# Empty places of a gather queue point at a row of zeros, and the indirect transfers carry no bound

## What was changed

Both tables get one more row, filled with zeros by two small stores on the SyncE queue. The index of an empty place is cut to 4096, that row, by one more VectorE instruction per queue. The indirect transfers have no bound any more, so every place moves a row, and the clearing of `gathered` is gone. The first gather also waits for the two stores.

```diff
@@ def build
-    t0 = nc.dram_tensor("h0_rows", [N, F], f32, kind="Internal").ap()
-    t1 = nc.dram_tensor("h_rows", [N, ROW], f32, kind="Internal").ap()
+    t0 = nc.dram_tensor("h0_rows", [N + 1, F], f32, kind="Internal").ap()
+    t1 = nc.dram_tensor("h_rows", [N + 1, ROW], f32, kind="Internal").ap()
...
-        zrow = sb("zrow", [1, F])
+        zrow = sb("zrow", [1, ROW])
@@ sync
             sp.dma_start(a2[:, :], a).then_inc(w_in, 16)
+            sp.wait_ge(consts, 1)
+            sp.dma_start(t0[N:N + 1, :], zrow[:, 0:F]).then_inc(zrow_in, 16)
+            sp.dma_start(t1[N:N + 1, :], zrow[:, :]).then_inc(zrow_in, 16)
@@ gpsimd
             gp.sem_inc(consts, 1)
-            n = step(gp.memset(G[:, :, :], 0.0))
-            gp.wait_ge(pool, n)
...
             gp.wait_ge(t0_in, 16)
+            gp.wait_ge(zrow_in, 16 * 2)
@@ gather_chunk
                         bass.IndirectOffsetOnAxis(ap=idx[g][:, c * CH + e:c * CH + e + 1], axis=0),
-                        bounds_check=N - 1, oob_is_err=False).then_inc(gath[slot(n)], 16)
+                        ).then_inc(gath[slot(n)], 16)
@@ gather_ends
                         bass.IndirectOffsetOnAxis(ap=eidx[g][:, t:t + 1], axis=0),
-                        bounds_check=P * CAP[g], oob_is_err=False).then_inc(ends[l][tile // 4], 16)
+                        ).then_inc(ends[l][tile // 4], 16)
@@ queue_indices
                 done(v.tensor_tensor(idx[g][:, :], idx[g][:, :], pad[:, 0:cap], ALU.add))
+                done(v.tensor_scalar(idx[g][:, :], idx[g][:, :], float(N), None, ALU.min))
                 v.sem_inc(queue_ready, 1)
```

More of the change, by code:

```diff
@@ L238, in build @@
         out_v = out.rearrange("(t p) f -> p t f", p=P)
-        t0_v = t0.rearrange("(t p) f -> p t f", p=P)
-        t1_v = t1.rearrange("(t p) c -> p t c", p=P)
+        t0_v = t0[0:N, :].rearrange("(t p) f -> p t f", p=P)
+        t1_v = t1[0:N, :].rearrange("(t p) c -> p t c", p=P)
         NCH = [[-(-cap[g] // CH) for g in range(GROUPS)] for cap in (CAP, CAP1)]
@@ L292, in _ @@
             for g in range(GROUPS):
-                sp.dma_start(run[g][P * CAP[g]:P * CAP[g] + 1, :], zrow[:, :]).then_inc(zrow_in, 16)
+                sp.dma_start(run[g][P * CAP[g]:P * CAP[g] + 1, :], zrow[:, 0:F]).then_inc(zrow_in, 16)
             for n in range(BEHIND, L0CH):
@@ L401, in _ @@
                     if l == 0 and nth == 1:
-                        gp.wait_ge(zrow_in, 16 * GROUPS)
+                        gp.wait_ge(zrow_in, 16 * (GROUPS + 2))
                         gp.wait_ge(last_mask, 1)
```

## The program it belongs to

```python
h = jnp.maximum(_layernorm(x, axis=-1), 0.0)
# layer 0: for each node the maximum of h over its neighbours, zero without any
x = x + _L0_gnn_ref(h, adj)
h = jnp.maximum(_layernorm(x, axis=-1), 0.0)
# layer 1: graph attention
#   h = input @ W
#   e = leaky_relu((h @ a_src)[:, None] + (h @ a_dst)[None, :])
#   valid = (adj > 0) & (h.sum(axis=1) != 0)[None, :]
#   att = softmax(where(valid, e, -1e9)), zeroed where not valid
#   attention = where(att >= 1e-4, att, 0) * (number of valid neighbours)
#   out = elu(h + attention @ h)
x = x + _L1_gnn_ref(h, W, a, adj, 4096)
return x
```

## The kernel as it stood

| what | before |
|---|---|
| time, median of 2 (range) | 743.0 us (742.64 to 743.35) |
| span of the profiled execution | 741.0 us |
| busy: VectorE / GpSimd / ScalarE / TensorE | 495.6 / 510.9 / 250.4 / 180.8 us |
| share of the chain that ended last: VectorE / GpSimd / issue | 36% / 36% / 15% |
| the gather instructions, 396 | 418.3 us busy, 1056 ns each |
| the end gathers, 63 | 68.1 us busy, 1080 ns each |
| last end gather of layer 0 ends, by the chain | 421.26 us |
| moved by the gather queue | 20.64 MB in 14688 packets, 11.5% of the DMA engines' span |
| x landed after its issue | 9.9 us |
| first adjacency tile: ScalarE begins to convert it | 15.57 us, done at 19.37 us |
| ScalarE's table load after the statistics of x | at 24.94 us, 1.28 us, then the root, 0.32 us |

### Its profile

One profiled execution on the slowest core, in us unless ns is written; L12 is line 12 of the kernel. 1 busy time (PEld: TensorE's weight loads), 2 busy tenths in 40 slices (PEclk: granted clock), 3 DMA queues, 4 the chain that ended last, 5 costly groups with the idle time before them and its releaser, 6 DMA issues.

```text
span 741.0 us, 6905 instructions
## 1 busy us (share of the span) xinstructions
PE 180.8 (24%) x1430; PEld 150.0 (20%) x1430; DVE 495.6 (67%) x1695; ACT 250.4 (34%) x403; POOL 510.9 (69%) x479
## 2 busy tenths in 40 slices
PE   0424568760555500000003574025000000000000
PEld 0324455540444400000003464025000000000000
DVE  8889988999999998802336634874802881750684
ACT  2668856760246400000002341101000790450373
POOL 7300277777777777777777628887777777777774
PEclk9967586675555555555556577557555555555555
DMA  8969959994199823323212461112100461351254
GB/s 322 364 230 411 390 197 415 408 409 180 41 332 417 318 72 130 144 85 107 78 40 75 101 186 44 26 28 56 34 9 15 136 204 46 83 185 33 72 197 115
DMA packets 40728, 124.78 MB, mean 168 GB/s; under 512 B 10587, under 2 KB 23838, under 8 KB 36460
## 3 DMA queue, kind: packets, MB, share of 16 engines
q1 hardware_dynamic: 20438, 96.31, 33.3%
q0 software_dynamic: 14688, 20.64, 11.5%
q10 hardware_dynamic: 5564, 7.44, 2.7%
HBM read 101.73 MB, written 32.28 MB: 181 GB/s over the span
## 4 chain that ended last, share of the span: by engine, by line
DVE 36%; POOL 36%; issue 15%; ACT 4%; DMA 3%; PE 2%; POOLq 1%; ACTq 1%; DVEq 1%
POOL gathered L375 31%; DVE K L814 9%; DVE running L770 8%; POOL arena L389 5%; DVE ps L978 3%; DVE diag L724 2%; DVE Q L923 1%; ACT running L446 1%; PE ps L574 1%; DVE L_rest L801 1%; ACT arena L536 1%; DVE L_rest L925 1%; DVE K L803 1%; DVE qv L843 1%; DVE st L737 1%
## 5 line engine op out<-in xcount | busy, mean ns | idle before, releaser
L375 POOL DMA_INDIRECT gathered<-h_rows,idx x396 | 418.3, 1056 | 190.5 <-issue 118.8
L574 PE MATMUL ps<-diag,arena 128*128 128x128 f16 x1024 | 106.6, 289 | 114.2 <-DVE K L814 53.9
L574 PEld LDWEIGHTS ps<-diag,arena 128*128 128x128 f16 x1024 | 92.7, 134 | 132.2 <-DVE K L814 74.9
L814 DVE MAX8 K<-ps 128x8 f32<-128x256 f32 x248 | 101.4, 424 | 9.1 <-PE ps L574 6.9
L770 DVE SCALAR_TENSOR_TENSOR running<-running,cont,gathered 128x128 f32<-128x128 f32 x217 | 75.8, 349 | 46.5 <-DMA gathered<-h_rows,idx 40.7
L422 ACT ACTIVATE arena<-arena 128x4096 f16<-128x4096 int32 x22 | 79.5, 3612 | 71.6 <-DVEq L828 50.4
L389 POOL DMA_INDIRECT arena<-running,eidx x63 | 68.1, 1080 | 19.2 <-issue 19.2
L536 ACT ACTIVATE arena<-gathered,arena 128x128 f32<-128x128 f32 x176 | 66.4, 400 | 19.3 <-DVEq L1204 15.8
L770 DVE SCALAR_TENSOR_TENSOR running<-running,cont,arena 128x128 f32<-128x128 f32 x173 | 61.0, 353 | 10.4 <-ACT arena L536 4.9
L493 ACT ACTIVATE sd<-mv,epsb 128x4 f32<-128x4 f32 x8 | 2.4, 297 | 159.3 <-DVEq L1085 159.3
L1171 DVE COPY qv<-gathered 128x8 f32<-128x8 f32 (+1 forms) x23 | 3.8, 187 | 76.2 <-DMA gathered<-h_rows,idx 75.9
(11 more groups left out here) (217 smaller groups left out, 449.9 us busy)
## 6 DMA issues: line engine op xcount, KB each, us to landing
arena<-in_adj_t SPq DMA_DIRECT2D x32, 2048.0 KB, 11.4
running<-running SPq DMA_DIRECT2D x38, 512.0 KB, 2.7
gathered<-h_rows,idx POOLq DMA_INDIRECT x396, 2.6
running<-running ACTq DMA_DIRECT2D x10, 512.0 KB, 7.8
h_rows<-arena SPq DMA_DIRECT2D x8, 260.0 KB, 3.3
h_rows<-running ACTq DMA_DIRECT2D x1, 2048.0 KB, 7.7
arena<-in_adj SPq DMA_DIRECT2D x1, 2048.0 KB, 9.9
out<-arena SPq DMA_DIRECT2D x8, 256.0 KB, 2.2
```

What stands on the lines that cost most here:

```text
L375: gp.indirect_dma_start(G[:, slot(n) * CH + e, 0:wide], None, src, bass.IndirectOffsetOnAxis(ap=idx[g][:, c * CH + e:c * CH + e + 1], axis=0),
L574: last = nc.tensor.matmul(ps[0][:, bank, at:at + P], mask[s][:, col:col + P], diag[:, c, :], start=c < 2, stop=c >= 2)
L814: ins = v.max(K[:, t % 2, s * M8:(s + 1) * M8], ps[0][:, s // 2, s % 2 * 2 * P:(s % 2 + 1) * 2 * P])
```

## Forecast, written ahead of the run

The prediction took GpSimd to bound layer 0 (first gather's start plus 252 times the cadence) and much of layer 1. Its sum was 743.0 - 4.5 + 1 = 739 us; it predicted 738 us, range 722 to 748.

## On the chip

The kernel now needs 1.8% less time.

The changed kernel takes 730.5 us (728.7 to 732.25, two runs) against 743.0 us before: ratio 0.9824, 95% interval 0.9802 to 0.9846. The time fell by 12.5 us where 5 were forecast.

A forecast was written before the change was run, and what follows sets the result against it.

The forecast's parts named there:

- the missing bound: Indirect transfers on GpSimd: dropping the bound was to leave the time per transfer as it was, nothing in the sum.
- many reads of one zero row: GpSimd's gather queue: about 9.5 MB more moved, adding some 0.5 us in all to the landings.
- The cadence should stay: GpSimd's gathers: the time from one transfer to the next, about 1.3 us, was to stay unchanged without the bound.
- 29 ns MOVE: GpSimd's sequencer: the bound's MOVE costs 29 ns and runs ahead of the gathers, its last at 671 us against 687.
- 0.1 us less per transfer: GpSimd's indirect transfers: if each needs 0.1 us less without a bound, 15 to 25 us more go.
- The added rows add a little to the landings: GpSimd's queue, 11.5% of the engines before: about 9.5 MB more adds some 0.5 us to landings of 2.6 us.
- the way to a slower kernel: Gather queue: back-to-back reads of one 512-byte row outlast the 1.3 us cadence, costing 30 us: 770 us.
- GpSimd never rests from 86 to 421 us: Layer 0, first gather to end: GpSimd always busy, with 252 gathers and end gathers making 328 us and a clearing 4.
- The start: Before the first gather: without the clearing VectorE's constants take about 1 us instead of 12.8, leaving about 4.5 us won.

## Looking back

### Why the prediction was wrong

It forecast 738 us, 5 below the 743 of before; measured were 730.5, inside the stated range of 722 to 748. The direction was right and the size less than half. The main cause of the measured gain is the bound: without it GpSimd needs 944 ns in place of 997 for a gather (median of 396) and 988 in place of 1080 for an end gather (mean of 63), and GpSimd paces layer 1, whose part of the span (first gather to the end) shrank from 302.6 to 286.8 us. With the bound back on every transfer and all else of the change kept, the gather took 997 ns again and the kernel 738.1 us.

That the forecast came as near as it did is in good part luck. Two terms were put at about nothing: the missing bound, and many reads of one zero row. With a zero row of its own for each of the 128 partitions the kernel took 707.9 us, 35.3 below the 743.2 of before; some 5 of these are the earlier start, so about 30 are the bound's (an estimate, as no run had the 128 rows with the bound). The one zero row then cost 22.6 us. The two errors mostly cancel.

**"The cadence should stay" was the step that failed.** The prediction looked for the bound's cost in the 29 ns MOVE, saw rightly that this MOVE runs ahead of the gathers, and saw rightly that a gather takes as long with many empty rows as with few. Neither says what the transfer instruction does with a bound: it takes 53 ns longer in the median, also when every index is inside. The term was set to 0; it is 15.8 us in layer 1, of which 11.4 are 176 gathers at 65 ns less in the mean and 4.4 are 31 end gathers at 143 ns less. The issue time of 0.30 us between gathers did not change, as read. No row of the kernel before had a transfer without a bound beside one with it, so the size could not be read there. The prediction did note that 0.1 us less per transfer would give 15 to 25 us more, but put almost nothing of it into its sum. That range was itself too low by its own account of layer 0, where 252 transfers at 0.1 us are 25 us before layer 1 adds anything.

**"The added rows add a little to the landings" was wrong too, in the other direction.** The share of GpSimd's queue was scaled by bytes. Before, 20.64 MB took 11.5% of 741 us, or 85 us of all 16 DMA engines; the added 9.65 MB brought that to 32.7% of 726.9, 238 us. So the added part took 153 us, which is 63 GB/s against 242 GB/s for the rows of before. With a zero row of its own for each partition, and so 128 addresses instead of one, the same bytes took 116 us in all. The packets of many transfers were under way at once, so these figures are loads, not speeds of one read. The consequence: the engines were 98% busy between 150 and 300 us (61% before), adjacency tiles and the stores of running rows landed late, and GpSimd waited 19.2 us for one store. The prediction named this as the way to a slower kernel, at 770 us. The mechanism is real; its price is 22.6 us, the difference between 730.5 and the 707.9 us with 128 zero rows, and nearly all of it falls in layer 0 (layer 1 starts at 440.1 against 420.0 us and takes 286.8 against 286.0).

**Whether it costs anything depends on the cadence.** With the bound and the clearing left in, reading the one row took 743.7 against 743.2 us, which is nothing. The search was late there too, since the store that the first end gather waits for went out at 288.6 us, but it landed in 3.2 us, and GpSimd was still busy with its gathers until 316 us. In the changed kernel the same store went out at 285.2 us, no later, and took 33.7 us, while GpSimd was through with its gathers at 300.4. Only the cadence of 1.25 us has this effect: with the bounds back everywhere and the earlier start kept, the store took 16.4 us and landed at 304.5, before GpSimd needed it at 311, and GpSimd waited 0.9 us in all for such stores. With the bounds back in layer 0 alone it took 3.2 us. A faster GpSimd issues more slow reads ahead of the store, and the transfers issued between 250 and 300 us fit that: GpSimd's queue took 60.3% of the DMA engines' time in the changed kernel against 51.8% with the bounds back in layer 0, and its gathers landed in 15.4 against 4.6 us. That this backlog is what held the store is argued and was not tried by itself. In any case, in layer 0 the missing bound is a loss: with the bounds put back in layer 0 alone the kernel took 721.7 us, and layer 1 started at 433.4 instead of 440.1 us. The statement that GpSimd never rests from 86 to 421 us was true of the kernel before and was taken for a property of the layer.

**The start was right, its survival was not.** The clearing on GpSimd shut VectorE out: four constants 12.8 us with it, 0.88 without, first gather 86.0 and 81.0 us. With the clearing moved to ScalarE and nothing else changed the kernel took 738.5 us against 743.2, which is 4.7 less where 4.5 were forecast. The Trainium skill (SBUF — State Buffer, the section "SBUF: two separate sides") says that VectorE, in instructions of certain kinds, and GpSimd share a pair of ports as an exclusive lock, which one of the two holds for a whole instruction while the other is fully blocked, and that ScalarE waits for nobody. The trace agrees, with 12.8 us beside GpSimd's clearing and 0.87 beside ScalarE's 12.3 us one. The page gives the pair to the one that starts first, and this the trace does not show: VectorE's first constant is recorded from 2.65 us, the clearing from 2.73, and it was VectorE that was held. In the full change these 5 us were then lost in layer 0, together with what the faster gathers won there: the last end gather of layer 0 starts at 421.1 us in the changed kernel and at 421.3 before (the table of before has these 421.3 us as its end, which is 1 us later).

The parts add up in the medians. From 743.2: reading the one row +0.4, the clearing gone -5.6 (738.1), the bounds gone -7.6 (730.5). In the profiled executions the last step is -8.7 us, itself a sum of -15.0 in layer 1 (286.8 against 301.8) and +6.3 ahead of it (440.1 against 433.8). With 128 zero rows layer 0 gains as well, and layer 1 starts at 420.0 us.

What stays open is why reads of one row are slow (one place in the memory, or something nearer to the engines) and how many different rows are enough; only 1 and 128 were run. What the transfer instruction does with a bound in its 53 ns can't be seen in a trace.

### What to carry to other kernels

In these runs a bound made every indirect transfer longer (53 ns in the median), whether an index was outside or not: if GpSimd paces a stage, multiply the price by the transfers of that stage, and read the saving only there. When empty indices are made valid, spread them over many rows; one shared dummy row showed here in the landings of all the other transfers (adjacency tiles 16.8 instead of 11.4 us) and cost 22.6 us. A slack that hides a cost ends when the engine that hid it becomes faster, so judge the parts of a change together and alone.

### What the runs showed of the hardware that was not expected

- An indirect transfer of 128 rows takes GpSimd 0.997 us with a bound and 0.944 us without (medians of 396), with the same 0.30 us before the next. With a bound it is 0.997 us whether the empty rows are skipped or moved.
- The same 30.29 MB on GpSimd's queue took 32.7% of the DMA engines' span with all empty places of a table on one row (512 bytes in layer 0), and 16.4% with 128 rows; gathers issued between 200 and 250 us landed in 56.6 and in 7.2 us (medians).
- With reads of one row under way, a store of 512 KB took 33.7 us when GpSimd issued a gather every 1.25 us, and 3.2, 3.2 and 16.4 us in the three kernels in which it issued one every 1.30 us (the store that layer 0's first end gather waits for).
- GpSimd's clearing of 14560 elements per partition (12.2 us) held four small VectorE instructions for 12.8 us; ScalarE's clearing of the same buffer (12.3 us) did not hold them (0.87 us).
